# The pairwise-product kernel: weights' terms in six steps, and a loop for the first batch's sums on TensorE

## The edit

The gathering of the terms starts after block P instead of after block S and runs in six steps, one for each block. GpSimd copies the terms that come from one field product shared by the second block and those with the lone field 20 (many small copies); VectorE adds the larger ones on top, the other way round from before. The lists of fields that VectorE, GpSimd and ScalarE read are all in `x_d` now (112 words a pair instead of 54), so that ScalarE's single fields take one copy a unit instead of four; `x_w` (90 words) is read by TensorE alone and has two places instead of three. The banks of the sums are four in fixed places (they were a ring of six), and TensorE runs the first batch's eight units as a loop of four turns of two units, with the wanted semaphore counts in registers.

```diff
 ROW_W = [f for name in "pqAsp" + "PQBSP" for f in block(name)]
 ROW_D = [f for name in "PQS" for f in block(name) + block(name)[:3]] + [f for name in "pqs" for f in block(name) + block(name)[:2]]
+D_B = len(ROW_D)
+ROW_D += block("B")
+D_SINGLES = len(ROW_D)
+ROW_D += block("p")[3:] + block("P") + block("Q") + block("p")[:3] + block("s")[3:] + block("S") + block("q") + block("s")[:4]
 WINDOW_AT = [44, 51, 58, 0, 6, 12]
 D_AT = {"P": 0, "Q": 10, "S": 20, "p": 30, "q": 38, "s": 46}
-W_B, D_LONE = 58, 26
+D_LONE = 26
...
-    PRODS, WS, DS = 2, 3, 3
+    PRODS, WS, DS = 2, 2, 3
...
             def with_second_block(letter):
 
                 for column, slot, w, x, x0, x1, y, g0, g1 in RECTANGLES:
-                    if y == letter:
-                        f, g, n = block(x)[x0:x1], block(y)[g0:g1], g1 - g0
-                        done = own_term((x1 - x0, n, len(block(y))),
-                                        lambda a, b, c: z_at(column, w, slot + a * n + b, block(y)[c]),
-                                        lambda a, b, c: y_at(block(y)[c], f[a], g[b]))
+                    if x != letter:
+                        continue
+                    f, g, n = block(x)[x0:x1], block(y), g1 - g0
+                    for m in range(len(g) - g0):
+                        done = own_term((x1 - x0, min(g1, len(g) - m) - g0),
+                                        lambda a, b: z_at(column, w, slot + a * n + b, g[g0 + b + m]),
+                                        lambda a, b: y_at(f[a], g[g0 + b], g[g0 + b + m]))
                 return done
 
-            def with_lone(letter):
-                i = block(letter)
+            def with_lone():
+
                 for column, slot, w, b0, b1 in LONE_LISTS:
-                    own_term((b1 - b0, len(i)), lambda b, c: z_at(column, w, slot + b, i[c]),
-                             lambda b, c: y_at(i[c], 21 + b0 + b, LONE))
-
-            pool.wait_ge(emptied, Y_BANKS_OF["S"])
-            for letter in "PQS":
-                within_block(letter)
-            for letter in "PQS":
-                done = with_second_block(letter)
-            done.then_inc(z_copied, 1)
-            for letter in "pqs":
+                    for x, y in ("pp", "pq", "ps", "qq", "qs", "ss"):
+                        f = [b for b in block(x) if b0 <= b - 21 < b1]
+                        if not f:
+                            continue
+                        at, i = slot + f[0] - 21 - b0, block(y)
+                        if x != y:
+                            own_term((len(f), len(i)), lambda j, c: z_at(column, w, at + j, i[c]),
+                                     lambda j, c: y_at(LONE, f[j], i[c]))
+                            continue
+                        for m in range(i[-1] - f[0] + 1):
+                            own_term((min(len(f), i[-1] - f[0] + 1 - m),), lambda j: z_at(column, w, at + j, f[j] + m),
+                                     lambda j: y_at(LONE, f[j], f[j] + m))
+
+            for letter in "PQSpqs":
                 pool.wait_ge(emptied, Y_BANKS_OF[letter])
                 within_block(letter)
-                with_lone(letter)
+                if letter == "S":
+                    with_lone()
                 with_second_block(letter).then_inc(z_copied, 1)
 
...
                 if u < DS:
 
                     sp.wait_ge(filled, Y_BANKS)
+                    sp.wait_ge(c1_ready, 1)
                 else:
                     sp.wait_ge(prod_ready, u - DS + 1)
                     sp.wait_ge(rest_ready, u - DS + 1)
+                    sp.wait_ge(singles_ready, u - DS + 1)
                 sp.dma_start(view(d_0 + u % DS * UNIT * D_WORDS, (D_WORDS, UNIT), (1, D_WORDS)),
                              x_d[:, u * UNIT:(u + 1) * UNIT, :]).then_inc(d_loaded[u % DS], 16)
 
...
+            def own_of_sevens(letter):
...
+                    add((3, 7 - m, len(i)), z, z if m else lambda x, j, c: y_at(7 * x + j, 7 * x + j, i[c]),
+                        lambda x, j, c: y_at(i[c], 7 * x + j, 7 * x + j + m))
+
+            def own_of_second_block(xy):
...
+                    if x + y == xy:
+                        f, g, i, n = block(x)[x0:x1], block(y)[g0:g1], block(y), g1 - g0
+                        def z(a, b, c):
+                            return z_at(column, w, slot + a * n + b, i[c])
+                        done = add((x1 - x0, n, len(i)), z, z, lambda a, b, c: y_at(i[c], f[a], g[b]))
...
+            def own_of_lone(letter):
+
+                i = block(letter)
...
+                    def z(b, c):
+                        return z_at(column, w, slot + b, i[c])
+                    add((b1 - b0, len(i)), z, z, lambda b, c: y_at(i[c], 21 + b0 + b, LONE))
...
             nc.vector.tensor_tensor(c1_all, c1_all, view(c1_second0, (1, SINGLES * HID)), ALU.add).then_inc(c1_ready, 1)
             dve.wait_ge(z_zeroed, 1)
             SEVENS = ("PQ", "QS", "SP")
+            dve.wait_ge(emptied, Y_BANKS_OF["P"])
+            mixed_of_triangles("P", "B")
+            mixed_of_triangles("P", "Q").then_inc(z_begun, 1)
+
+            dve.wait_ge(emptied, Y_BANKS_OF["Q"])
+            mixed_of_rectangles(("PQ",))
+            mixed_of_triangles("Q", "B")
+            mixed_of_triangles("Q", "S").then_inc(z_begun, 1)
+            dve.wait_ge(z_begun, 1)
+            own_of_triangles("P", "Q")
+            dve.wait_ge(z_copied, 1)
+            own_of_second_block("PQ")
+
             dve.wait_ge(emptied, Y_BANKS_OF["S"])
+            mixed_of_rectangles(("QS", "SP"))
+            mixed_of_triangles("S", "B")
+            mixed_of_triangles("S", "P").then_inc(z_begun, 1)
+            dve.wait_ge(z_begun, 3)
+            own_of_rectangles(("PQ",), "S")
+            own_of_triangles("Q", "S")
+            own_of_triangles("S", "P")
+            dve.wait_ge(z_copied, 2)
+            own_of_second_block("QS")
 
...
             dve.wait_ge(emptied, Y_BANKS_OF["s"])
             own_of_rectangles(SEVENS, "s")
+            own_of_sevens("s")
             own_of_triangles("q", "s")
+            own_of_lone("s")
             mixed_of_rectangles(("qs", "sp"))
             mixed_of_triangles("s", "p")
             mixed_of_triangles("s", "A").then_inc(z_begun, 1)
+            dve.wait_ge(z_begun, 6)
             own_of_rectangles(("qs", "sp"), "Ap")
             own_of_triangles("s", "A")
             own_of_triangles("s", "p")
+            dve.wait_ge(z_copied, 5)
+            own_of_second_block("qs")
+            dve.wait_ge(z_copied, 6)
+            own_of_second_block("sp").then_inc(z_ready, 1)
             dve.wait_ge(z_ready, 1)
             for u in range(UNITS):
                 products(u)
...
 
             def singles(u):
 
-                act.wait_ge(w_loaded[u % WS], 16 * (u // WS + 1))
-                for column in range(4):
-                    done = nc.scalar.copy(
-                        view(prod0 + u % PRODS * UNIT * PROD + column * LISTED, (PROD, UNIT), (1, SINGLES)),
-                        view(w_0 + u % WS * UNIT * W_WORDS + SINGLES_AT[column], (W_WORDS, UNIT), (1, SINGLES)))
-                done.then_inc(singles_ready, 1)
-
+                act.wait_ge(d_loaded[u % DS], 16 * (u // DS + 1))
+                nc.scalar.copy(view(prod0 + u % PRODS * UNIT * PROD, (PROD, UNIT), (LISTED, 4), (1, SINGLES)),
+                               view(d_0 + u % DS * UNIT * D_WORDS + D_SINGLES, (D_WORDS, UNIT), (SINGLES, 4), (1, SINGLES)))\
+                    .then_inc(singles_ready, 1)
+
+            act.wait_ge(z_ready, 1)
             for u in range(PRODS):
                 singles(u)
             for q in range(FOURS):
                 act.wait_ge(filled, SETUP_BANKS + q + 1)
                 for s in range(2):
                     nc.scalar.copy(view(s0[n % 2] + s * PAIRS + t, (B, LISTED), (1, FOUR)),
-                                   banks[2 * q % RING + s][:, 0:LISTED * FOUR].rearrange("p (n b) -> p n b", b=FOUR))\
+                                   banks[2 * (q % 2) + s][:, 0:LISTED * FOUR].rearrange("p (n b) -> p n b", b=FOUR))\
                         .then_inc(emptied, 1)
                 u = (q + 1) * FOUR // UNIT - 1
                 if (q + 1) * FOUR % UNIT == 0 and u + PRODS < UNITS:
 
             ORDER = [(0, 0), (3, 0), (0, 1), (3, 1), (1, 0), (2, 0)]
 
-            def sum_four(q):
-
-                u, half = divmod(q * FOUR, UNIT)
-                if half == 0:
-                    pe.wait_ge(w_loaded[u % WS], 16 * (u // WS + 1))
-                    pe.wait_ge(singles_ready, u + 1)
-                    pe.wait_ge(prod_ready, u + 1)
-                    pe.wait_ge(rest_ready, u + 1)
-                pe.wait_ge(emptied, emptied_through_four(q - 3) if q >= 3 else SETUP_BANKS)
+            def sum_four(unit_place, half, four_place):
+
                 for r in range(FOUR):
-                    t = half + r
+                    t = half * FOUR + r
                     for column, part in ORDER:
```

(104 more changed lines are left out.)

## What the kernel has to compute

```python
h = x                                                # B=512, M=39 fields, D=64
outs = []
for W in (W0, W1):                                   # 39x39x128, then 39x128x128
    h = jnp.einsum('bid,bjd,ijh->bhd', x, h, W)
    outs.append(h)
out = jnp.concatenate(outs, axis=1).sum(axis=-1)
```

## Where the time went without the edit

| what | before |
|---|---|
| median of 3 runs | 347.92 us (347.75 to 350.98) |
| profiled execution, its own time / span | 350.88 us / 349.1 us |
| PE busy, share of the span | 262.2 us (75%) |
| DVE busy | 205.3 us (59%) |
| ACT busy | 137.5 us (39%) |
| POOL busy | 96.5 us (28%) |
| mean granted TensorE clock | 0.941 of full speed |

### Profiler output for the unedited kernel

The page is one execution under the profiler, slowest core; times in us unless marked ns, Lnnn a source line. Parts: engine busy times, 40 slices in busy tenths (PEclk is TensorE's granted clock), DMA queues, the critical chain, the costliest instruction groups (busy, mean ns, idle before and its releaser), DMA issues.

```text
span 349.1 us, 16242 instructions
## 1 busy us (share of the span) xinstructions
PE 262.2 (75%) x7325; PEld 225.7 (65%) x7325; DVE 205.3 (59%) x734; ACT 137.5 (39%) x366; POOL 96.5 (28%) x221
## 2 busy tenths in 40 slices
PE   0999999000595454579789879789889878889997
PEld 0555555000694343469788779678878777789996
DVE  1100599999944887797557675576757766640000
ACT  1577777000397444443325223342245334422000
POOL 9400572200402468642223222232224222300000
PEclk9999999655599999989989989999999999999999
DMA  7610000400002333342223332233223322200000
GB/s 271 264 42 0 3 1 1 161 1 0 0 2 71 98 115 112 98 140 74 71 71 82 105 94 86 72 86 105 93 73 111 110 77 71 73 4 19 0 2 15
DMA packets 10869, 25.10 MB, mean 72 GB/s; under 512 B 1200, under 2 KB 5808, under 8 KB 10672
## 3 DMA queue, kind: packets, MB, share of 16 engines
q1 hardware_dynamic: 10224, 23.54, 21.9%
q10 hardware_dynamic: 576, 0.52, 0.4%
HBM read 23.54 MB, written 0.52 MB: 69 GB/s over the span
## 4 chain that ended last, share of the span: by engine, by line
PE 72%; issue 21%; ACT 4%; DMA 2%; SPq 0%
PE out_ps L603 32%; PE stage L583 24%; PE stage L553 15%; ACT arena L501 3%; DMA arena<-in_w 2%; PE stage L561 1%; ACT arena L527 0%; ACT arena L516 0%; SPq L290 0%; SPq L289 0%; ACT arena L508 0%
## 5 line engine op out<-in xcount | busy, mean ns | idle before, releaser
L583 PE MATMUL stage<-arena 64*32 64x115 f32 (+4 forms) x6144 | 84.6, 234 | 43.0 <-issue 38.5
L603 PE MATMUL out_ps<-arena 128*128 128x128 f32 x920 | 113.6, 284 | 4.2 <-issue 4.2
L603 PEld LDWEIGHTS out_ps<-arena 128*128 128x128 f32 x920 | 109.0, 198 | 8.8 <-issue 8.1
L527 ACT COPY arena<-stage 128x460 f32<-128x460 f32 x128 | 63.1, 545 | 120.2 <-PE stage L583 119.0
L583 PEld LDWEIGHTS stage<-arena 64*32 64x32 f32 x6144 | 72.9, 105 | 51.7 <-issue 48.7
L419 DVE TENSOR_TENSOR arena<-arena 128x224 f32<-128x224 f32 (+1 forms) x192 | 63.0, 394 | 67.6 <-PE stage L583 67.6
L278 POOL TENSOR_TENSOR arena<-arena 128x24 f32<-128x24 f32 x96 | 46.7, 512 | 173.0 <-PE stage L583 144.2
L422 DVE TENSOR_TENSOR arena<-arena 128x392 f32<-128x392 f32 (+5 forms) x288 | 90.7, 383 | 0.0
L318 DVE TENSOR_TENSOR arena<-arena 128x18 f32<-128x18 f32 (+32 forms) x252 | 51.9, 288 | 21.1 <-ACT arena L497 21.0
L553 PE MATMUL stage<-arena 128*128 128x390 f32 x156 | 53.7, 507 | 7.9 <-DMA arena<-in_w 7.9
L553 PEld LDWEIGHTS stage<-arena 128*128 128x128 f32 x156 | 30.5, 196 | 30.4 <-issue 10.0
(11 more groups left out here) (7 smaller groups left out, 2.2 us busy)
## 6 DMA issues: line engine op xcount, KB each, us to landing
arena<-in_x_w SPq DMA_DIRECT2D x32, 360.0 KB, 3.3
arena<-in_x_d SPq DMA_DIRECT2D x32, 216.0 KB, 3.8
arena<-in_w SPq DMA_DIRECT2D x1, 1344.0 KB, 10.4
arena<-in_c SPq DMA_DIRECT2D x2, 640.0 KB, 11.9
arena<-in_w SPq DMA_DIRECT2D x2, 390.0 KB, 3.5
arena<-in_w SPq DMA_DIRECT2D x1, 768.0 KB, 7.6
out<-arena ACTq DMA_DIRECT2D x4, 128.0 KB, 1.7
arena<-in_w SPq DMA_DIRECT2D x1, 384.0 KB, 6.1
```

The lines of the kernel that those rows point to most:

```text
L527: nc.scalar.copy(view(s0[n % 2] + s * PAIRS + t, (B, LISTED), (1, FOUR)), banks[2 * q % RING + s][:, 0:LISTED * FOUR].rearrange("p (n b) - ...
L583: done = nc.tensor.matmul(banks[2 * q % RING + s][WIDE * column:WIDE * (column + 1), 0:LISTED * FOUR] .rearrange("p (n b) -> p b n", b=FOU ...
L603: done = nc.tensor.matmul(to, view(s0[n % 2] + k * B, (1, B)), weights, start=k == 0, stop=k == LISTED - 1, skip_group_check=True)
```

## On the chip

New time over old: 1.030, so slower.

The kernel became slower: 360.73 us median of 10 runs against 348.99 us, ratio 1.030 (95% interval 1.024 to 1.037). The profiled execution took 357.95 us (span 356.2 us) against 350.88 us (349.1 us) before, so the traces show 7.1 us of the loss.

What follows compares the result with a forecast made beforehand. The prediction took TensorE to end the chain almost everywhere, waiting for the weights' terms and in the first batch's nine units. Sum: 348 - 11.7 (terms) + 6 (loads in the cycle) + 2 (slips) = 344 us, range 335 to 355.

Steps and rivals of the forecast that it cites:

- Terms ready 11 to 12 us earlier: Before the transposes: the weights' terms ready near 79 us instead of 90.8, a gain of 11 to 12 us, all on the path.
- VectorE's additions 46 us: In gathering the weights' terms: VectorE's additions, 51.9 us before, take 46 us as about 74 small ones go to GpSimd.
- The load enters the loop's cycle: First batch's nine units: loads start when unit u-2 is summed; 12.5 us for two units, about 53 us instead of 46.9.
- The later batches: After the nine units: loads plus products (9.7 us) just fit under two units of TensorE's work; 2 us allowed for slips.
- the likeliest case: Whole kernel: 344 us, from 348 - 11.7 + 6 + 2; faster by over 1% was given 0.50.
- The strongest rival: TensorE's loop: half clock or code stalls at jumps, 16 us turns, later units slip, about 355 us; slower by over 1% 0.22.

## Review

### Why the prediction was wrong

The main cause of the loss is x_d's load: it has twice the bytes, and it is issued only after the wait for one of the two places of x_w. With the two loads of a unit issued in the other order, and nothing else touched, the change ran at 0.984 of the time before (0.974 to 0.994) instead of 1.030; with x_d back at 216 KB (GpSimd and ScalarE then read other fields than the reference asks for) at 1.004 (0.999 to 1.009). The same bytes alone, added to the kernel before with no reader, made it 1.039 (1.030 to 1.048). Two other parts of the change gain: the terms in six steps alone ran at 0.962 (0.954 to 0.970), and the loop is worth 2.7% (written out, the change took 1.058 instead of 1.030). Two places for x_w and four banks for the sums were not tried alone; in the change's trace TensorE never waits for x_w, and for a bank to be emptied 0.2 us in all in the later batches.

- **Terms ready 11 to 12 us earlier: right.** The transposes began at 78.7 instead of 90.8 us, and the terms alone saved 13.4 us (3.8% of 350.28 us).
- **VectorE's additions 46 us: right within 2 us**, 47.5 us measured (189 additions, where the estimate's about 74 out and 15 in make 193).
- **The load enters the loop's cycle, 12.5 us for two units and about 53 us for nine: right.** The turns of the loop took 12.8 to 13.1 us, the nine units up to the first weighing 53.1 us instead of 46.8. In the chain of waits a load of 4.4 us (5 were estimated), products of 4.8 and a sum of 2.5 to 3.3 us (2.7) stand one behind the other. That the parts come to the estimate is in part luck: the shorter load makes up for the sum, which is longer at a mean clock of 0.81 (0.99 before).
- **The later batches: this step failed.** The prediction held that a unit's loads and products (9.7 us) just fit under two units of TensorE's work, and allowed 2 us for slips. The stretch from the first weighing to the last sum grew by 12.4 us (163.8 to 176.2), and by 13.2 us against the kernel with the early terms alone on one chip. Products did come in time nearly everywhere: two or three units in each trace of the change waited for them, 1.8 and 2.2 us in all. What was left out is that these batches were already held up by TensorE's own code, which is loaded in pages of 256 instructions: before, 18 waits (22.4 us) stood at the ends of such pages, each until the next page had landed. After, the same 18 waits and one ahead of them took 30.5 us. Part of the growth goes with late products: each of the five waits for products is followed 3.4 to 3.7 us later by a wait for code of 1.8 to 2.1 us, where the kernel with the early terms alone waits 1.0 to 1.2 us.
- **Size and lateness together.** Where x_d is neither large nor late (before, and the terms alone) this stretch took 163.8 and 162.5 us, with 22.4 and 23.6 us of waits for code. With the bytes but no late x_d (the kernel before with the added load, and the change with its two loads in the other order) it took 166.4 and 166.6 us, with 23.4 and 24.1 us; with a late but small x_d (the change at 216 KB) 167.6 us, with 25.5 us. With both, in the change's two traces, it took 176.2 and 175.7 us, with 30.5 and 29.7 us. The traces come from more than one chip, but neither alone gives the loss of this stretch in any of them, and it is not simply that more bytes delay the code.
- **The clock**: the likeliest case had no term for it. In the later batches of the change TensorE ran 13.7 us at 1.2 GHz, its lower level, against 3.4 us with the terms alone on the same chip and 9.2 us in the first trace before. Half of that time is lost, I estimate: about 5 us of 13.2 on that chip, about 2 us of 12.4 in the first pair. Each of the four falls in the change's trace came with or within 2 us of the end of a wait of TensorE of 2.0 to 2.8 us, so lost time may bring more; a wait of 2.1 us that ended at 272.7 us was followed by none.
- **The strongest rival, about 355 us through turns of 16 us at half the clock or with stalls at the loop's jumps: near in time, wrong in cause.** The turns took 13 us, and turns two to four loaded no code at all (48 pages in place of 57). That later units slip too, as it said, is what happened.

With 12.4 us in the place of the 2 us, the predicted sum is 354.7 us, 6.7 us above 348, near the 7.1 us of the traces. The medians differ by some 5 us more; no trace of those runs says where.

What stays open: why the waits for code grow when a large x_d is also late. The loads in the other order move the same bytes at the same moments (the x_d that goes with a unit's x_w is then the next unit's), yet their waits for code were 24.1 us instead of 30.5 us. And the kernel with the added load ran 3.9% longer than before, of which its trace puts 2.6 us into the later batches and 3 us into the nine units, against a trace from another chip; where the rest went is not shown. x_d at its old size and ahead of x_w at once, with the loop and the terms, was not tried.

### What to carry to other kernels

A load that waits in line behind another load's buffer waits for that buffer too: when a buffer loses a place, look at what stands behind it in the same issuing queue, and put the load that starts the longest chain first. Idle time by "issue" in a long program without loops can be code arriving; count the instruction loads and see whether the waits end just behind them. Data that come a little late can then cost twice: each product that TensorE had to wait 0.2 to 1.3 us for was followed by a wait for code of about 2 us. A stage that "just fits" on the average of its rows has no room for late data and late code at once.

### What the runs showed of the hardware that was not expected

- **GpSimd can be shut out by a VectorE that is already running.** In the run with x_d loaded first, VectorE's products ran from 113.75 to 124.7 us without a gap, and three GpSimd products of 128x24 elements, begun at 115.75 us, ended only at 125.2 us (9.43 us; 0.4 us each in the later batches of the same run). Before the change the same operation averaged 883 ns in the first batch and 389 ns in the later ones. In six of the traces (all but those of the added load and of x_d at 216 KB) 13 products of this form took over 1 us, 4.5 to 9.1 us each, and all 13 began when VectorE had already been running for 4.0 to 4.7 us. Where the two began together, when x_d landed, GpSimd was not held up, and VectorE's six products took 2.0 instead of 1.64 us, as here in the change:

```profile
114.75 2.03 DVE L411 TENSOR_TENSOR arena<-arena 128x224 f32<-128x224 f32 x6 [0.26 <-DMA arena<-in_x_d]
...
114.80 1.12 POOL L286 TENSOR_TENSOR arena<-arena 128x24 f32<-128x24 f32 x3 [3.21 <-DMA arena<-in_x_d]
```

  The Trainium skill ("SBUF — State Buffer", "Who interferes with whom") says that a VectorE instruction with two inputs in SBUF contends with a GpSimd instruction that reads SBUF; the trace agrees, and shows that the wait can last over many VectorE instructions, not one.
- **A loop of 768 instructions on TensorE ran its later turns from what was loaded in the first**: no code page came between 104.7 and 148.0 us, while in the kernel before, with the same units written out, one came every 3.4 to 4.5 us.
- **The first batch's clock differs between traces**: a mean of 0.99 in the trace before and 0.65 in that of the early terms alone, with the same sums; the nine units took 46.8 and 49.1 us.
